# Where the attention stage prepares the next batch, and where its output gate is multiplied in

## The chip, the cores and the metric

The kernel runs on one core of a Trainium2 chip. The metric is the device time of one execution in microseconds; smaller is better. Its engines are named TensorE (PE, with PEld for its weight loads), VectorE (DVE), ScalarE (ACT), GpSimd (POOL) and SyncE (SP, which here only issues transfers). Each runs its own list of instructions in order and waits for the others on semaphores.

## The reference, cut to what matters

Two layers of gated cross attention and feed-forward, each added to x through tanh of a gate. The change touches the third of the four steps, the attention of layer 1, and what stands between it and the second.

```python
x = x + jnp.tanh(g_xattn[0]) * _L0_xattn_ref(_layernorm(x), ctx_2048, mask)
x = x + jnp.tanh(g_ffn[0]) * _L0_ffn_ref(_layernorm(x), norm_w, gate_w, w13, w2, ...)
x = x + jnp.tanh(g_xattn[1]) * _L1_xattn_ref(_layernorm(x), ctx_2048, Wq, Wk, Wv, Wo, ...)
x = x + jnp.tanh(g_ffn[1]) * _L1_ffn_ref(_layernorm(x), ...)

def _L0_ffn_ref(...):            # 32 experts, 4 for each token, plus a shared one
    ...
    routed = jnp.zeros_like(x).at[tok].add(out_slots * flat_w[order][:, None])
    return residual + (routed + shared)

def _L1_xattn_ref(draft_hidden, context_hidden, ...):   # 16 heads, 4 key heads, 128 wide
    ...
    scores = jnp.einsum('bhqd,bhkd->bhqk', q, k) * SCALE
    probs = jax.nn.softmax(scores, axis=-1)
    attn = jnp.einsum('bhqk,bhkd->bhqd', probs, v)
    return attn.transpose(0, 2, 1, 3).reshape(bsz, draft_len, H * HD) @ Wo.T
```

x has 4 batches of 256 tokens of 256 numbers. So the rows of x that attention normalises are ready only when the four expert outputs of each token are combined, weighted and added.

## The kernel before, in words

The program has five stages with a barrier between them: layer 0's cross attention (stage_a), routing of layer 0's experts (stage_b_route), the experts (stage_b_experts), layer 1's attention (stage_c), and layer 1's experts (stage_d). x stays on the core as k.X, eight tiles of 128 tokens, two for each batch.

**Parts.** Products that must be accurate run on TensorE as three passes over a high and a low part of each operand. ScalarE writes the high part as a copy in a rounded type, VectorE subtracts it from the original to get the low part. The attention's weights (k.wall: for each of four key heads 1536 columns of query, key and value weights, WP, and 1024 of output weights, WO) are split this way at the end of stage_b_route, in pieces: ScalarE (L394), VectorE (L528), and a store to the DRAM buffer wparts (L351). Two buffers `parts` alternate; ScalarE may write a piece only when the store of the piece before the last has landed. ScalarE does one piece after each of the sixteen copies of the context's keys and values (L389), with two squares (L373) between. SyncE's last act in the stage is to wait for all stores. Stage_c then fetches the parts of each key head again and again from wparts.

**Attention.** Stage_c walks through 16 units (a batch and a key head), each of 8 tile steps T (two query tiles by four heads), 128 steps and a tail of ten. The order on each engine is written out by hand in its loop `for T in range(LAST)`, as are the delays between the steps. At step T TensorE computes the scores of T + 2 (L892), turns the probabilities of T (L900), multiplies earlier ones with the values (L911) and, every second step, does an output projection (L925); in some steps it projects and turns what unit u + 2 or u + 1 needs (L859, L864, L883). VectorE takes the maximum (maximum, L1141), the low part of the turned probabilities (prob_low, L1147), the low parts of turned keys and queries (turned_lo, L1136), of outputs (o_low, L1152), the inverse of the sums (inverse), and adds the projected output, times that inverse, to x (accumulate, L1170) in odd steps. The norm of queries and keys, by Newton steps on 128x10 numbers (newton, L54 to L77), stands in steps 7, 0 and 1 of a unit. GpSimd rotates queries and keys (rope, L1239 to L1243), scales them by that norm (scale, L1251), computes the values' low part (L1257, L1258), and issues the gathers of expert outputs (L1218).

**Preparing a batch.** `prepare(b, t)` for t from 0 to 14 is VectorE's list for batch b: eight additions of gathered rows to k.Z (add_routed, L1083), x updated by them with the second gate (update_x, L1086), layer norm sums (norm_sums, L1090), statistics (norm_stats, L1095, L1097), three Newton iterations (norm_newton, L54 to L62), and the normalised rows (norm_z, L1108). TensorE's turn_z, ScalarE's z_high and VectorE's z_low (L1112) make the turned high and low parts from them: for batch b in units 4b - 3 and 4b - 2. Before the change, batch 0 is prepared ahead of the loop and batch b + 1 in the first two units of batch b, a piece in each of 15 steps in a row: steps 0 to 14, 32 to 46 and 64 to 78. Gathers of batches 0 and 1 are issued in the head of the stage, those of batch 2 in units 0 and 1, of batch 3 in units 4 and 5.

**The third gate** k.tg[:, 2] (tanh of the attention's gate) is multiplied into the inverse sums, 32 times a 128x4 instruction (L1162).

## Time and profile before

| | |
|---|---|
| runs | 922.03 us median of 3 (918.43 to 924.47) |
| profiled execution | 921.41 us, span 919.7 us, mean granted TensorE clock 0.89 |
| busy share of the span | TensorE 75%, VectorE 67%, ScalarE 46%, GpSimd 43% |
| stage_b_route's end, from 105 to 151 us | VectorE busy 14.65 us, DMA share 0.79 |
| stage_c's head, from 277 to 329 us | TensorE busy 15.58 us, VectorE 17.87 us |
| stage_c's loop, from 329 to 746 us | TensorE busy 373.13 us, VectorE 361.33 us |

The span goes from the first to the last instruction; the rest of the profiled execution's own time lies around it. Busy shares are means over stages. The granted clock is TensorE's, as a share of 2.4 GHz. DMA share is the mean busy share of the sixteen DMA engines.

### The profile page before, as it was taken

What the parts mean: (1) busy time and instruction counts of PE and PEld (TensorE: products, weight loads), DVE (VectorE), ACT (ScalarE), POOL (GpSimd) and SP (SyncE); (2) the same over time, 40 slices, a digit from 0 to 9 for tenths busy, and PEclk for the clock granted to TensorE, in tenths of its full rate; (3) what the DMA queues carried; (4) which work ended last, traced back from release to release, by engine and by line L of the source; (5) the groups of instructions that cost most, each with busy time, mean ns of one, the idle gap of its engine ahead of it and who ended that gap; (6) DMA issues with size and microseconds to landing.
All of it is one profiled execution on the core that took longest, in us unless ns stands there. A gap on an engine that the chain in (4) does not pass through costs nothing. (4 is left out here: it accounts for less than half of the span.)

```text
span 919.7 us, 13142 instructions
## 1 busy us (share of the span) xinstructions
PE 690.1 (75%) x3670; PEld 559.3 (61%) x3670; DVE 617.9 (67%) x1392; ACT 424.0 (46%) x1168; POOL 399.4 (43%) x438
## 2 busy tenths in 40 slices
PE   1137773988890478889888999889999983758994
PEld 1024422766770356677776777777778772648993
DVE  5978522322332468988899889998888977736645
ACT  1003363221220266666656776667777643624421
POOL 1300772232426577755556655455566103640015
PEclk9557797998995678999989999999999995979997
DMA  8364495788768622322344222333301113541423
GB/s 349 130 251 147 160 336 200 252 248 271 250 201 327 249 80 104 107 91 86 121 149 149 81 100 72 127 126 127 125 18 54 47 47 125 169 136 47 124 91 120
DMA packets 72579, 137.89 MB, mean 150 GB/s; under 512 B 6960, under 2 KB 52672, under 8 KB 70976
## 3 DMA queue, kind: packets, MB, share of 16 engines
q1 hardware_dynamic: 64656, 120.96, 38.3%
q0 software_dynamic: 4608, 12.59, 3.9%
q10 hardware_dynamic: 3248, 3.54, 1.1%
q8 instruction: 31, 0.51, 0.2%
q14 instruction: 36, 0.29, 0.1%
HBM read 92.24 MB, written 44.83 MB: 149 GB/s over the span
## 5 line engine op out<-in xcount | busy, mean ns | idle before, releaser
L1009 ACT ACTIVATE prob<-score_bank,neg_max 128x512 f32<-128x512 f32 x128 | 87.5, 684 | 32.9 <-DVE neg_max L1141 32.2
L1141 DVE TENSOR_REDUCE neg_max<-score_bank 128x1 f32<-128x512 f32 x128 | 87.3, 682 | 7.0 <-PE score_bank L892 6.9
L1251 POOL TENSOR_TENSOR roped<-roped,nw_y 128x512 f32<-128x512 f32 (+1 forms) x48 | 42.9, 909 | 100.6 <-DVE nw_y L1077 100.6
L900 PE MATMUL prob_bank<-ident,prob 128*128 128x128 f32 x512 | 77.6, 275 | 2.3 <-DVE probT0l L1147 2.3
L900 PEld LDWEIGHTS prob_bank<-ident,prob 128*128 128x128 f32 x512 | 64.6, 142 | 20.7 <-issue 3.5
L707 DVE TENSOR_TENSOR ehid<-eup,egate 128x256 f32<-128x256 f32 x32 | 13.6, 425 | 85.0 <-ACT egate L686 85.0
L1239 POOL TENSOR_TENSOR rope_c<-raw_q,cos_q 128x512 f32<-128x512 f32 x32 | 41.8, 1307 | 57.7 <-PE pt_bank L883 54.2
L656 PE MATMUL eup<-exT,w 128*128 128x256 f32 x256 | 65.6, 402 | 0.8 <-ACT exT L683 0.6
L1170 DVE SCALAR_TENSOR_TENSOR X<-out_bank,inv,X 128x256 f32<-128x256 f32 x128 | 61.4, 480 | 6.2 <-PE out_bank L925 3.9
L362 POOL DMA_INDIRECT xbuf<-b_h,b_send x32 | 35.7, 1117 | 61.8 <-DVE b_send L503 52.4
L1243 POOL TENSOR_TENSOR roped<-rope_c,rope_s 128x512 f32<-128x512 f32 (+1 forms) x48 | 53.0, 1104 | 3.8
L686 ACT ACTIVATE egate<-eup 128x256 f32<-128x256 f32 x32 | 12.3, 383 | 91.6 <-PE eup L656 91.6
L656 PEld LDWEIGHTS eup<-exT,w 128*128 128x128 f32 x256 | 49.5, 204 | 7.9 <-issue 1.8
L1147 DVE TENSOR_TENSOR probT1l<-prob_bank,probT1h 128x512 fp32r<-128x512 f32 x64 | 44.1, 689 | 14.8 <-ACT probT1h L1015 14.0
L1015 ACT ACTIVATE probT0h<-prob_bank 128x512 fp32r<-128x512 f32 x64 | 38.2, 597 | 28.9 <-PE prob_bank L900 28.1
L1440 POOL DMA_INDIRECT r_raw<-sorted_y,r_slot x16 | 16.4, 1028 | 79.6 <-DMA sorted_y<-ys 75.0
L623 POOL TENSOR_TENSOR ctx_c<-ctx_kv,cos_c 128x512 f32<-128x512 f32 (+1 forms) x8 | 10.1, 1268 | 91.0 <-ACT exT L683 91.0
L1015 ACT ACTIVATE probT1h<-prob_bank 128x512 fp32r<-128x512 f32 x64 | 38.3, 599 | 21.7 <-PE prob_bank L900 20.7
L1147 DVE TENSOR_TENSOR probT0l<-prob_bank,probT0h 128x512 fp32r<-128x512 f32 x64 | 44.0, 687 | 2.7 <-ACT probT0h L1015 1.7
L647 PE MATMUL eturn<-ident,ex 128*128 128x128 f32 x128 | 21.5, 296 | 25.9 <-DMA ex<-xbuf 25.6
L439 PE MATMUL b_ps<-wall,ctxT 128*128 128x512 f32 x64 | 31.9, 647 | 11.6 <-ACT ctx_kv L389 11.5
L987 ACT ACTIVATE squares<-raw_q 128x128 bf16<-128x128 f32 x128 | 37.7, 302 | 0.1
(445 smaller groups left out, 2197.1 us busy)
## 6 DMA issues: line engine op xcount, KB each, us to landing
c_wp<-wparts SPq DMA_DIRECT2D x16, 1536.0 KB, 6.9
c_wo<-wparts SPq DMA_DIRECT2D x16, 1024.0 KB, 5.4
wparts<-b_parts SPq DMA_DIRECT2D x16, 640.0 KB, 3.7
xbuf<-zeros SPq DMA_DIRECT2D x8, 1024.0 KB, 16.3
w<-in_w SPq DMA_DIRECT2D x32, 256.0 KB, 3.7
ex<-xbuf SPq DMA_DIRECT2D x32, 256.0 KB, 4.0
ybuf<-ey SPq DMA_DIRECT2D x32, 256.0 KB, 3.2
wall<-in_attention_w SPq DMA_DIRECT2D x4, 1280.0 KB, 11.0
```

The costliest lines, as they stand in the source:

```text
L362: pool.indirect_dma_start(k.xbuf, bass.IndirectOffsetOnAxis(ap=send[:, n:n + 1], axis=0), h[:, i, :], None, bounds_check=SLOTS - 1, oob_is ...
L656: ins = pe.matmul(up[j % 2][:, m * CAP:(m + 1) * CAP], w13[j][:, c, m * FF0:(m + 1) * FF0], xT[j % 2][:, c, :], start=(c == 0), stop=(c == ...
L900: ins = pe.transpose(prob_bank[T % 2][:, c * P:(c + 1) * P], prob[T % 4][:, c * P:(c + 1) * P], k.ident[:, :])
L987: ins = act.activation(squares[:, i, :], x, ACT.Square, accum_out=ssq[:, i:i + 1])
L1009: act.activation(prob[T % 4][:, :], score_bank[T % 2][:, :], ACT.Exp, bias=neg_max[:, i:i + 1], accum_out=total[:, i:i + 1]).then_inc(m.ex ...
L1015: act.activation(probT[G % 2][0][:, :, T % REP, :], prob_bank[T % 2][:, :].rearrange("p (c q) -> p c q", c=4), ACT.Copy).then_inc(m.prob_h ...
L1141: dve.tensor_reduce(neg_max[:, T % RING:T % RING + 1], score_bank[T % 2][:, :], AX, ALU.max, negate=True).then_inc(m.bias_ready, 1)
L1147: dve.tensor_tensor(probT[G % 2][1][:, :, T % REP, :], prob_bank[T % 2][:, :].rearrange("p (c q) -> p c q", c=4), hi.bitcast(F32), ALU.sub ...
L1170: dve.scalar_tensor_tensor(k.X[:, i, :], out_bank[:, h % 2 * D:(h % 2 + 1) * D], inv[G % 2][:, h:h + 1], k.X[:, i, :], ALU.mult, ALU.add)\
L1239: pool.tensor_tensor(rope_c[:, 0:w, :], x, c, ALU.mult)
L1243: pool.tensor_tensor(roped_x[j][:, :, :], rope_c[:, 0:w, :], rope_s[:, 0:w, :], ALU.add).then_inc(m.roped, 1)
L1251: pool.tensor_tensor(roped_x[j][:, :, :], roped_x[j][:, :, :], nw_y[:, lo:hi].unsqueeze(2).to_broadcast([P, hi - lo, HD]), ALU.mult)\
```

## The change

Three edits. The weights are split in 20 pieces of 512 columns instead of 16 of 640, so that of five pieces of a key head the last two hold output weights alone; in these, ScalarE multiplies the third gate in as the scale of its copy, and VectorE as a scalar of its subtraction. The four pieces more follow behind ScalarE's sixteen copies. The multiplication of the inverse sums by the gate is dropped. And the preparing of batches is laid out anew: batch 1 in the head, batch 2 in the even steps 8 to 36, batch 3 in the even steps 40 to 68.

```diff
-        PIECE = WALL // 4
-        PIECES = 4 * KVH
+        PIECE = WALL // 5
+        PIECES = 5 * KVH
+        OUT_PIECE = WP // PIECE
...
-                sp.wait_ge(parts_stored[j], 8 * PIECES)
+                sp.wait_ge(parts_stored[j], 16 * (PIECES // 2))
...
+            def part_high(n):
+
+                at_least(act, parts_stored[n % 2], 16 * (n // 2))
+                if n % 5 < OUT_PIECE:
+                    act.activation(parts[n % 2][:, 0, :], raw_piece(n), ACT.Copy).then_inc(parts_hi, 1)
+                else:
+                    act.activation(parts[n % 2][:, 0, :], raw_piece(n), ACT.Copy, scale=k.tg[:, 2:3]).then_inc(parts_hi, 1)
...
-                at_least(act, parts_stored[n % 2], 16 * (n // 2))
-                act.activation(parts[n % 2][:, 0, :], raw_piece(n), ACT.Copy).then_inc(parts_hi, 1)
+                part_high(n)
             act.wait_ge(ctx_copied, 2 * NT)
             square(NT * KVH - 2)
             square(NT * KVH - 1)
+            for n in range(2 * NT, PIECES):
+                part_high(n)
...
-                dve.tensor_tensor(parts[n % 2][:, 1, :], raw_piece(n), parts[n % 2][:, 0, :].bitcast(F32), ALU.subtract).then_inc(parts_lo, 1)
+                if n % 5 < OUT_PIECE:
+                    dve.tensor_tensor(parts[n % 2][:, 1, :], raw_piece(n), parts[n % 2][:, 0, :].bitcast(F32), ALU.subtract).then_inc(parts_lo, 1)
+                else:
+                    dve.scalar_tensor_tensor(parts[n % 2][:, 1, :], raw_piece(n), k.tg[:, 2:3], parts[n % 2][:, 0, :].bitcast(F32), ALU.mult, ALU.subtract)\
+                       .then_inc(parts_lo, 1)
...
+        PREPARE = TILES + 7
...
-                    act.wait_ge(m.inv_step, 2 * ((T - RING) // REP + 1))
+                    act.wait_ge(m.inv_step, (T - RING) // REP + 1)
...
-                dve.wait_ge(m.inv_step, 2 * G + 1)
-                dve.tensor_scalar(inv[G % 2][:, :], inv[G % 2][:, :], k.tg[:, 2:3], None, ALU.mult).then_inc(m.inv_step, 1)
...
-            for t in range(TILES + 7):
+            for t in range(PREPARE):
                 prepare(0, t)
+            for t in range(3):
+                prepare(1, t)
             z_low(0)
+            for t in range(3, TILES + 2):
+                prepare(1, t)
             for part in range(3):
                 newton(0, part)
+            for t in range(TILES + 2, PREPARE):
+                prepare(1, t)
...
-                b = u // KVH + 1
-                if b < B and u % KVH < 2 and T % (2 * TILES) < TILES + 7:
-                    prepare(b, u % KVH * TILES + t)
+                for b in range(2, B):
+                    since = T - ((b - 2) * KVH + 1) * TILES
+                    if since >= 0 and since % 2 == 0 and since // 2 < PREPARE:
+                        prepare(b, since // 2)
```

In the orders below a line begins with the line number in its own kernel; the changed one has other numbers from L300 on (L1083 of before is L1098, L1136 is L1151, L1141 is L1156, L1147 is L1162, L1162 of before is gone).

ScalarE at the end of stage_b_route, the last rows before the barrier; ctx_kv is the copy of keys and values, b_ctx_sq the squares, b_parts the high part of a piece. Before:

```order
L389 ACTIVATE ctx_kv<-b_ps 128x512
L373 ACTIVATE b_ctx_sq,ctx_ssq<-ctx_kv 128x128 x2
L394 ACTIVATE b_parts<-wall 128x640
L373 ACTIVATE b_ctx_sq,ctx_ssq<-ctx_kv 128x128 x2
L271 UNCONDITIONAL_BRANCH
```

Now:

```order
L398 ACTIVATE ctx_kv<-b_ps 128x512
L374 ACTIVATE b_ctx_sq,ctx_ssq<-ctx_kv 128x128 x2
L380 ACTIVATE b_parts<-wall 128x512
L374 ACTIVATE b_ctx_sq,ctx_ssq<-ctx_kv 128x128 x2
L380 ACTIVATE b_parts<-wall 128x512 x2
L382 ACTIVATE b_parts<-wall,tg 128x512 x2
L271 UNCONDITIONAL_BRANCH
```

Four more pieces, of 512 columns as all, stand behind the last squares; the last two carry the gate (tg).

VectorE in the head of stage_c, from batch 0's normalised rows to the start of the first normalisation of queries and keys (nw_v); c_got0 and c_got1 are the gathered rows of even and odd batches. Before:

```order
L1108 TENSOR_SCALAR Z<-X,c_mv,c_rstd 128x256 x2
L1112 TENSOR_TENSOR z_part0l<-pt_bank,z_part0h 128x512
L1073 TENSOR_SCALAR nw_v<-ssq 128x10
L54 TENSOR_SCALAR nw_y<-nw_v 128x10
L55 TENSOR_SCALAR nw_y<-nw_y 128x10
```

Now:

```order
L1123 TENSOR_SCALAR Z<-X,c_mv,c_rstd 128x256 x2
L1098 SCALAR_TENSOR_TENSOR Z<-c_got1,share,Z 128x256 x3
L1127 TENSOR_TENSOR z_part0l<-pt_bank,z_part0h 128x512
L1098 SCALAR_TENSOR_TENSOR Z<-c_got1,share,Z 128x256 x5
L1101 SCALAR_TENSOR_TENSOR X<-Z,tg,X 128x256 x2
L1105 BN_STATS c_six<-X 128x6 x2
L1088 TENSOR_SCALAR nw_v<-ssq 128x10
L54 TENSOR_SCALAR nw_y<-nw_v 128x10
L55 TENSOR_SCALAR nw_y<-nw_y 128x10
```

Batch 1's additions, updates and sums moved in on both sides of z_low.

VectorE a little later in the same head, from the end of that normalisation (nw_y) to the first low parts and maxima. Before:

```order
L61 SCALAR_TENSOR_TENSOR nw_t<-nw_t,nw_v 128x10
L62 SCALAR_TENSOR_TENSOR nw_y<-nw_t,nw_y 128x10
L1077 TENSOR_SCALAR nw_y<-nw_y 128x8
L1136 TENSOR_TENSOR kT0l<-prob_bank0,kT0h 128x512
L1136 TENSOR_TENSOR qT0l<-prob_bank1,qT0h 128x512
L1136 TENSOR_TENSOR qT0l<-out_bank,qT0h 128x512
```

Now, from the same place:

```order
L1092 TENSOR_SCALAR nw_y<-nw_y 128x8
L1110 BN_AGGR c_mv<-c_six 128x2 x2
L1112 TENSOR_SCALAR c_var<-c_mv 128x2
L54 TENSOR_SCALAR c_rstd<-c_var 128x2
L55 TENSOR_SCALAR c_rstd<-c_rstd 128x2
L60 TENSOR_TENSOR c_tmp<-c_rstd 128x2
L61 SCALAR_TENSOR_TENSOR c_tmp<-c_tmp,c_var 128x2
L62 SCALAR_TENSOR_TENSOR c_rstd<-c_tmp,c_rstd 128x2
```

Two more iterations and the two instructions of norm_z follow there, and only then the three low parts: batch 1's norm stands ahead of them.

VectorE in steps 8 and 9 of the loop (unit 1), from step 8's last iteration to the sum's inverse (inv0) and beyond. Before:

```order
L62 SCALAR_TENSOR_TENSOR nw_y<-nw_t,nw_y 128x10
L1086 SCALAR_TENSOR_TENSOR X<-Z,tg,X 128x256 x2
L1147 TENSOR_TENSOR probT0l<-prob_bank0,probT0h 128x4x128
L1152 TENSOR_TENSOR oT0l<-o_bank0,oT0h 128x512
L1141 TENSOR_REDUCE neg_max<-score_bank1 128x1
L1160 RECIPROCAL inv0<-total 128x4
L1162 TENSOR_SCALAR inv0<-inv0,tg 128x4
L60 TENSOR_TENSOR nw_t<-nw_y 128x10
L61 SCALAR_TENSOR_TENSOR nw_t<-nw_t,nw_v 128x10
L62 SCALAR_TENSOR_TENSOR nw_y<-nw_t,nw_y 128x10
L1077 TENSOR_SCALAR nw_y<-nw_y 128x8
L1090 BN_STATS c_six<-X 128x6 x2
```

Now:

```order
L62 SCALAR_TENSOR_TENSOR nw_y<-nw_t,nw_y 128x10
L1098 SCALAR_TENSOR_TENSOR Z<-c_got0,share,Z 128x256
L1162 TENSOR_TENSOR probT0l<-prob_bank0,probT0h 128x4x128
L1167 TENSOR_TENSOR oT0l<-o_bank0,oT0h 128x512
L1156 TENSOR_REDUCE neg_max<-score_bank1 128x1
L1175 RECIPROCAL inv0<-total 128x4
L60 TENSOR_TENSOR nw_t<-nw_y 128x10
L61 SCALAR_TENSOR_TENSOR nw_t<-nw_t,nw_v 128x10
L62 SCALAR_TENSOR_TENSOR nw_y<-nw_t,nw_y 128x10
L1092 TENSOR_SCALAR nw_y<-nw_y 128x8
L1162 TENSOR_TENSOR probT0l<-prob_bank1,probT0h 128x4x128
L1156 TENSOR_REDUCE neg_max<-score_bank0 128x1
```

Step 8 holds batch 2's first addition in place of batch 1's update, step 9 neither sums nor the multiplication by the gate.

## Rows read from the trace of the kernel before

**Rows 1.** Busy time by stretch: units 1, 4, 5, 6, 9, 10 of the loop, and unit 3.

```profile
core 0: us, PE busy (x) PEld busy (x) DVE busy (x) ACT busy (x) POOL busy (x), PEclk, DMA share, GB/s
356.55:384.25 27.70, 23.06 (x131) 18.77 (x131) 25.57 (x63) 18.07 (x56) 19.14 (x22) 1.00 0.24 82
413.11:438.71 25.60, 23.94 (x142) 19.96 (x141) 21.08 (x46) 18.09 (x55) 14.19 (x18) 1.00 0.33 116
438.71:465.46 26.75, 24.43 (x142) 20.02 (x141) 24.62 (x53) 18.31 (x56) 15.75 (x19) 1.00 0.32 109
465.46:496.34 30.88, 26.33 (x142) 22.22 (x141) 29.18 (x68) 18.06 (x56) 18.26 (x21) 0.89 0.32 110
496.34:525.15 28.81, 24.55 (x146) 20.38 (x145) 24.42 (x49) 18.68 (x56) 17.07 (x20) 1.00 0.34 119
577.48:605.58 28.10, 24.43 (x142) 20.01 (x141) 26.01 (x66) 18.42 (x56) 14.41 (x18) 1.00 0.30 104
605.58:632.69 27.11, 24.19 (x146) 20.43 (x145) 22.70 (x50) 18.54 (x56) 14.25 (x18) 1.00 0.30 106
```

**Rows 2.** All instructions of line L1083: duration ns min/median/max.

```profile
L1083 DVE SCALAR_TENSOR_TENSOR Z<-c_got,share,Z x32: 476/485/1131, 292.0 to 582.0; 128x256 f32<-128x256 f32 x32
```

**Rows 3.** Timeline of VectorE at stage_b_route's end: start us, us, instruction, idle before.

```profile
106.35 1.55 DVE L528 TENSOR_TENSOR b_parts<-wall,b_parts 128x640 fp32r<-128x640 f32 x2
111.89 0.83 DVE L528 TENSOR_TENSOR b_parts<-wall,b_parts 128x640 fp32r<-128x640 f32 x1 [3.99 <-ACT b_parts L394]
...
138.81 0.83 DVE L528 TENSOR_TENSOR b_parts<-wall,b_parts 128x640 fp32r<-128x640 f32 x1 [2.20 <-ACT b_parts L394]
...
143.83 0.83 DVE L528 TENSOR_TENSOR b_parts<-wall,b_parts 128x640 fp32r<-128x640 f32 x1 [1.93 <-ACT b_parts L394]
...
150.78 0.18 DVE L693 TENSOR_SCALAR ctx_ssq<-ctx_ssq 128x32 f32<-128x32 f32 x1 [3.88 <-PEq L271]
```

**Rows 4.** Busy time by stretch there (columns as in rows 1).

```profile
125.00:130.00 5.00, 3.29 (x8) 1.17 (x7) 1.58 (x2) 3.11 (x12) 4.02 (x4) 1.00 0.94 347
...
140.00:145.00 5.00, 1.30 (x4) 0.23 (x2) 1.65 (x2) 3.60 (x12) 0.00 (x0) 0.98 0.68 262
```

**Rows 5.** DMA issues from 137 to 151 us: KB each, median us to landing.

```profile
wparts<-b_parts SPq DMA_DIRECT2D x5, 640.0 KB, 3.4
```

**Rows 6.** Timeline of VectorE in stage_c's head.

```profile
300.46 0.25 DVE L1095 BATCH_NORM_AGGREGATE c_mv<-c_six 128x2 f32<-128x6 f32 x2
...
303.12 0.74 DVE L1108 TENSOR_SCALAR Z<-X,c_mv,c_rstd 128x256 f32<-128x256 f32 x2
305.69 0.69 DVE L1112 TENSOR_TENSOR z_part0l<-pt_bank,z_part0h 128x512 fp32r<-128x512 f32 x1 [1.84 <-ACT z_part0h L963]
315.70 1.05 DVE L1073 TENSOR_SCALAR nw_v<-ssq 128x10 f32<-128x10 f32 x1 [9.32 <-ACT squares L987]
...
321.88 0.17 DVE L1077 TENSOR_SCALAR nw_y<-nw_y 128x8 f32<-128x8 f32 x1
324.58 0.69 DVE L1136 TENSOR_TENSOR kT0l<-prob_bank,kT0h 128x512 fp32r<-128x512 f32 x1 [2.53 <-ACT kT0h L1001]
```

**Rows 7.** Timeline of GpSimd there; five instructions stand between these, without a gap.

```profile
322.13 2.61 POOL L1251 TENSOR_TENSOR roped<-roped,nw_y 128x256 f32<-128x256 f32 x3 [1.33 <-DVE nw_y L1077]
...
327.70 0.73 POOL L1243 TENSOR_TENSOR roped<-rope_c,rope_s 128x256 f32<-128x256 f32 x1
```

**Rows 8.** Timeline of GpSimd and VectorE in unit 2.

```profile
388.10 0.74 POOL L1240 TENSOR_TENSOR rope_s<-raw_q,sin_q 128x256 f32<-128x256 f32 x1
...
388.24 0.67 DVE L54 TENSOR_SCALAR nw_y<-nw_v 128x10 int32<-128x10 int32 x1
...
389.60 1.29 POOL L1243 TENSOR_TENSOR roped<-rope_c,rope_s 128x512 f32<-128x512 f32 x1
389.80 1.12 DVE L61 SCALAR_TENSOR_TENSOR nw_t<-nw_t,nw_v 128x10 f32<-128x10 f32 x1
```

**Rows 9.** Timeline of VectorE in unit 3, step 5.

```profile
433.67 1.17 DVE L1162 TENSOR_SCALAR inv<-inv,tg 128x4 f32<-128x4 f32 x1
```

**Rows 10.** Timeline of TensorE in unit 3.

```profile
423.76 0.44 PE L883 MATMUL pt_bank<-ident,kv_in 128*128 128x128 f32 x2 [0.27 <-POOL roped L1251]
```

6 lines of the change are left out of this document (3 added, 3 removed).

## The prediction

> **What bounds the kernel now.** I read the page first, then cut the span into stages, then the attention stage into its sixteen units (one batch and one key head each, eight tile steps), and last the instructions of the engines that wait. The page's busy shares (the table above) are an average over stages with different limits, so each edit has to be priced in its own stage.
>
> In the attention's loop, cut at the exponential of each unit's first tile, a unit without any combination or norm work takes 25.60 us with TensorE busy for 23.94 of it (the stretch from 413.11) [rows 1]; units 7, 11, 12 and 13 are the same within 0.04 us. There TensorE is the bound, with 1.7 us of gaps. The units in which VectorE prepares the next batch are longer: 27.70 for unit 1, 26.75 and 30.88 for units 4 and 5, 28.10 for unit 9 (unit 8 is as unit 4), and the followers of 5 and 9, which turn the prepared rows, 28.81 and 27.11 [rows 1]. VectorE is busy 22.7 to 29.2 us in them and often what TensorE waits for. In unit 5 the granted clock also fell to 0.89, after TensorE had waited for VectorE. What the preparing costs is thus not its busy time (eight additions of 485 ns [rows 2], two updates, two sums, twelve small steps, two norm instructions, some 10 us a batch) but the excess over 25.6 us.
>
> Two other stretches matter. The end of the routing stage is a ring of two buffers: ScalarE writes the high part of a piece, VectorE the low part, a store empties the buffer, then ScalarE may fill it again. The last low part ends at 146.90 and the next stage starts at 150.78 [rows 3], nothing lies beside it: this ring is the path. The head of the attention stage is a serial chain through all engines, VectorE idle for 9.3 us inside it, waiting for ScalarE's squares [rows 6].
>
> **Term 1, the pieces of the attention weights: 16 of 640 become 20 of 512.** The bytes stay the same, the round trips of each buffer go from 8 to 10. A round trip is the distance of every second low part: 5.54 us at the start (106.35 to 111.89), 5.02 at the end (138.81 to 143.83) [rows 3]. Before 136 us GpSimd's scatters share the DMA engines, which stand at 0.94 and 347 GB/s; later the share is 0.68 [rows 4]. By bytes alone a crowded trip would shrink to 0.8 x 5.54 = 4.4 us; if only the engine parts shrink, to 5.25. I take 4.8, nearer to the bytes because the DMA engines are nearly full. A quiet trip: 128x512 instead of 128x640 saves about 0.3 us on the two engines (0.83 to 0.69 for the low part), and of the landing, 3.4 us for 640 KB [rows 5], between nothing and a fifth (0.7); half of that gives 4.4. There are now nine trips from the first to the last low part of a buffer: 6.5 x 4.8 + 2.5 x 4.4 = 42.2, so 106.35 + 42.2 = 148.5, plus 1.9 to the other buffer's (2.2 now, estimated down), 0.7 for it and 3.5 until the stage ends (3.88 now): 154.6 against 150.78. ScalarE's copies and squares between the pieces fit into its waits, as now. **+3.5 us**, from +0.8 (all by bytes) to +8 (engine parts only). That eight of the twenty now carry the gate (a multiply in an instruction that is issued anyway) costs nothing to 0.06 us each, read from 485 ns for 256 columns with a scalar from memory [rows 2].
>
> The Trainium skill's page "DMA: Bandwidth & Descriptors", in "Anatomy of one DMA", fits a transfer as about 2.0 us plus its bytes at 436 GB/s (for GpSimd's path); by that 640 KB take 3.5 us, near the row's 3.4, and 512 KB 3.2, so smaller pieces save 0.3 us a trip and not a fifth. By this rule the trips are 5.0 and 4.4 to 4.5 us, the term is about 5 us, and the whole forecast 920. This is the rule that speaks against the change.
>
> **Term 2, the head.** Batch 1's preparing now stands in VectorE's head. Three additions stand ahead of the low part of batch 0's rows: from 303.86 they take 1.5 us and end at 305.4, before ScalarE is ready for that low part at 305.69 [rows 6]; behind VectorE wait TensorE's projections. Five additions, two updates and two sums follow in the idle 9.3 us, 4.4 us of work plus a wait for the last gathers: they end, by my estimate, between 312 and 315, before the squares at 315.70. Both are hidden; if the last gathers are 2 us later, 1 us comes out. Not hidden is what stands behind the first normalisation: norm_stats, the three iterations and the two norm instructions, sixteen instructions, are ahead of turned_lo(0, 0). For batch 0 the same piece took from 300.46 to 303.86, 3.4 us, with GpSimd only issuing. Now it starts at 322.05, when GpSimd starts its scalings at 322.13 and computes until 328.43 [rows 6, 7]. What a small VectorE instruction on SBUF costs beside GpSimd shows in unit 2: 0.67 us at 388.24, ended with GpSimd's own of 388.10, and 1.12 at 389.80, ended with the one of 389.60, instead of 0.17 [rows 8]: about one gets through per GpSimd instruction. Nine of those run until 328.43, three or four small ones and the norms are left: the block ends at about 329.6. turned_lo(0, 0) had started at 324.58 after an idle of 2.53; it is 5.1 us late, but three of them now run back to back, so the first score is about 4.5 late. Without collisions it would be 322.05 + 3.4, 0.9 late, and 0.4 at the score. I take **+4 us**, bounds +0.4 and +5.1.
>
> **Term 3, the loop.** (a) The multiplication by the gate is gone, 32 times 0.20 us, or 1.1 us where it collided with GpSimd as at 433.67 [rows 9]. At that place VectorE waits afterwards anyway, so the 1.1 us are worth nothing in a steady unit. The other one of each unit stands ahead of the last iteration of the norm of queries and keys, for which GpSimd's scaling and then TensorE wait 0.27 us [rows 10]; that wait shrinks by 0.2. Thirteen units and the end of the loop: 3.0 us, between 1 and 4.
>
> (b) Batch 1 leaves units 0 and 1. Unit 1's excess is 2.1 us, of which 0.6 is a collision of its small steps that stays; in unit 0 one addition stands on VectorE's path and TensorE waits for it, 0.5 to 1. Together 2.3 us, between 1 and 3.
>
> (c) Batches 2 and 3 are spread over every second step of units 1 to 4 and 5 to 8. Their excess now is 1.15 + 5.28 (units 4, 5), 1.15 + 2.50 (units 8, 9), and of units 6 and 10, whose first steps the two norm instructions delay, 0.4 and 0.9: 11.4 us [rows 1]. Even steps hold neither an accumulation nor a turned low part, so three of four pieces fall in idle time. The fourth falls at a unit's step 0, just ahead of the norm that GpSimd and TensorE wait for: four additions (0.5), two pairs of updates (0.9), two iterations (0.6), 5 us in all, of which I count 4. In unit 5 GpSimd's gathers still push its rope onto VectorE's norm; I leave 2.3 us of its 5.28. Net 5.1 us, between 2.5 and 9.4. The waits that this adds: the first addition at step 8 needs gathers that GpSimd issues late in unit 0 and that land, by my estimate, about when VectorE arrives; behind it would stand a low part and a maximum.
>
> Loop: 3.0 + 2.3 + 5.1 = **-10.4 us**, bounds -4.5 and -16.4.
>
> **Sum.** The profiled execution took 921.41 us, 1.7 more than its span of 919.7, and 0.6 less than the median of 922.03. 921.4 + 3.5 + 4 - 10.4 = **918.5 us**. A measurement of this kernel tells about 1% (9 us) from no change.
>
> **Rivals.** *The ring keeps its trip time* (slower side). If a trip is ruled by landing and waiting, not by bytes, ten trips cost what two more of 5.0 to 5.5 us cost: +8 to +10.5 instead of +3.5, with the rest as forecast 923 to 925.5. For it: the quiet trips with a third of the DMA share free are only a tenth shorter than the crowded ones. Against: 0.94 of the engines busy. It decides from a trip of 5.0 us in both stretches (nine of them make the term +7), where the change stops paying. *The head runs free*: the norm of batch 1 takes its 3.4 us, as for batch 0; 918.5 - 3 = 915.5. For it: the scalings have never been seen beside such steps. Against: ropes and value parts stand among the nine. The Trainium skill's page "SBUF — State Buffer", in "SBUF: two separate sides", has the port that VectorE and GpSimd share held for a whole instruction by whichever starts first; by it the scalings block too and this rival fails. *The loop falls back to 25.6 everywhere*: collisions and the clock's fall in unit 5 vanish as VectorE is earlier, loop -16, total 913. Against: the gathers stay at their places. *The loop gains little*: step 0 and step 8 hold up what the odd steps give back, loop -4.5, total 924.
>
> **How the numbers follow.** Forecast 0.42, the ring 0.13, free head 0.18, full loop 0.15, little loop 0.12. The range goes from 910 (full loop with a free head) to 926 (ring at its dearest). Faster by over 1% is below 912.8: the full loop in part, and with a free head, 0.17. Slower by over 1% is above 931.3: ring and little loop together, 0.04. The rest, 0.79, is within 1%.
>
> **What would show it.** Right: low parts of one buffer 4.4 to 4.8 us apart and the experts' stage 3 to 4 us later; in the head small steps of 0.6 to 1 us behind the first normalisation and turned_lo(0, 0) 4 to 5 us after its old distance; units 9 and 11 to 13 at 25.4 us, units 3 and 7 at or above 25.6, units 4 and 8 at 25.8 to 26.2. Wrong: trips of 5 us, a head at its old length, a unit 5 still at 30 us, or a wait for the gathers at step 8 of over 1 us.

## Result and profile after

The changed kernel takes 923.27 us, median of 20 runs (920.96 to 929.57), against 919.94 us (914.10 to 926.82, 20 runs) before. The ratio is 1.005, 95% interval 1.0029 to 1.0071: 4.6 us slower, between 2.7 and 6.5. The forecast was 918.5, 2.9 us faster than its base. So it moved the other way, within 1%.

One profiled execution of either kernel, cut at four places:

| | before | after | change | forecast |
|---|---|---|---|---|
| ring: first low part of a piece to the next stage's first VectorE instruction | 44.43 | 48.32 | +3.9 | +3.5 |
| from there to the end of the first norm of queries and keys | 171.27 | 171.28 | 0 | 0 |
| head: from there to the first exponential | 6.69 | 11.21 | +4.5 | +4 |
| loop: first exponential of unit 0 to that of unit 15 | 402.28 | 398.92 | -3.4 | -10.4 |
| from there to the end of the span | 188.68 | 188.19 | -0.5 | in the loop's term |

(The sum of these is 4.5; the first low part itself began 1.4 us later.) The ring and the head came near their forecast, and the loop with the end gave back 3.9 of 10.4 us. The equal times of the second row are chance: over the sixteen kernels profiled here that stretch took 163.0 to 171.3 us.

**The ring.** VectorE at stage_b_route's end in the changed kernel, which answers to [rows 3]:

```profile
140.66 0.75 DVE L541 SCALAR_TENSOR_TENSOR b_parts<-wall,tg,b_parts 128x512 fp32r<-128x512 f32 x1 [1.61 <-ACT b_parts L382]
...
145.16 0.69 DVE L539 TENSOR_TENSOR b_parts<-wall,b_parts 128x512 fp32r<-128x512 f32 x1 [1.68 <-ACT b_parts L380]
...
151.77 0.75 DVE L541 SCALAR_TENSOR_TENSOR b_parts<-wall,tg,b_parts 128x512 fp32r<-128x512 f32 x1 [1.33 <-ACT b_parts L382]
156.10 0.18 DVE L707 TENSOR_SCALAR ctx_ssq<-ctx_ssq 128x32 f32<-128x32 f32 x1 [3.58 <-PEq L271]
```

A trip of one buffer is 145.16 - 140.66 = 4.50 us here. Of eighteen trips the first two are 4.98 and 6.06 and one is 5.09, the others are 4.44 to 4.79. The multiply by the gate (L541) costs 0.75 against 0.69 us. Over the whole ring a store lands 0.6 us sooner (issues on the page of the profile, before and now):

```profile
wparts<-b_parts SPq DMA_DIRECT2D x16, 640.0 KB, 3.7
wparts<-b_parts SPq DMA_DIRECT2D x20, 512.0 KB, 3.1
```

**The head.** VectorE behind the first norm of queries and keys, and GpSimd beside it, which answer to [rows 6, 7]:

```profile
327.21 0.17 DVE L1092 TENSOR_SCALAR nw_y<-nw_y 128x8 f32<-128x8 f32 x1
327.29 0.24 DVE L1110 BATCH_NORM_AGGREGATE c_mv<-c_six 128x2 f32<-128x6 f32 x2
327.56 0.54 DVE L1112 TENSOR_SCALAR c_var<-c_mv 128x2 f32<-128x2 f32 x1
328.13 0.97 DVE L54 TENSOR_SCALAR c_rstd<-c_var 128x2 int32<-128x2 int32 x1
329.13 0.97 DVE L55 TENSOR_SCALAR c_rstd<-c_rstd 128x2 int32<-128x2 int32 x1
...
334.19 0.73 DVE L1123 TENSOR_SCALAR Z<-X,c_mv,c_rstd 128x256 f32<-128x256 f32 x2
334.84 0.68 DVE L1151 TENSOR_TENSOR kT0l<-prob_bank,kT0h 128x512 fp32r<-128x512 f32 x1
```

```profile
327.46 2.61 POOL L1271 TENSOR_TENSOR roped<-roped,nw_y 128x256 f32<-128x256 f32 x3 [1.33 <-DVE nw_y L1092]
...
333.02 0.72 POOL L1263 TENSOR_TENSOR roped<-rope_c,rope_s 128x256 f32<-128x256 f32 x1
```

GpSimd computes from 327.46 to 333.74 without a gap, and the small steps of batch 1's norm take up to 0.97 us; the one of 329.13 ends at 330.10, GpSimd's third scaling at 330.07. VectorE had waited 4.56 us for the squares ahead of this norm, so batch 1's additions, updates and sums were hidden. The low part of the turned keys starts 7.46 us after the first norm's end (334.84 - 327.38) instead of 2.53.

**The loop.** Busy time by stretch in the changed kernel, units 1, 3, 4, 5, 6, 9 and 10, which answers to [rows 1] (columns: length, then busy us and instructions of TensorE, its weight loads, VectorE, ScalarE, GpSimd, granted clock, DMA share, GB/s):

```profile
366.01:393.10 27.09, 22.84 (x131) 18.85 (x131) 22.64 (x44) 17.86 (x55) 19.46 (x22) 1.00 0.25 88
422.66:449.19 26.53, 24.36 (x142) 20.02 (x141) 22.41 (x56) 18.31 (x55) 14.20 (x18) 1.00 0.32 112
449.19:476.39 27.20, 24.34 (x142) 20.02 (x141) 22.45 (x52) 18.30 (x55) 15.37 (x19) 1.00 0.31 108
476.39:505.74 29.35, 25.32 (x142) 21.34 (x141) 24.55 (x48) 18.06 (x55) 18.30 (x22) 0.94 0.34 114
505.74:535.33 29.59, 24.83 (x146) 20.45 (x145) 25.09 (x49) 18.57 (x56) 17.28 (x21) 1.00 0.34 117
589.06:614.39 25.33, 23.95 (x142) 19.99 (x141) 19.74 (x44) 18.09 (x55) 14.21 (x18) 1.00 0.34 113
614.39:640.33 25.94, 24.50 (x146) 20.37 (x145) 20.35 (x45) 18.68 (x56) 14.20 (x18) 1.00 0.33 112
```

A unit without any preparing is now 25.33 us (unit 9; 11 to 13 are the same) against 25.60: the dropped multiplication. But units 3 and 4 hold only every second piece and stand 1.20 and 1.87 us above that; unit 4 held a piece in each step before and stood 1.15 above its 25.60. VectorE in unit 3 shows what the pieces stand beside (step 0 of the unit begins at 426.92):

```profile
424.00 0.99 DVE L1183 SCALAR_TENSOR_TENSOR X<-out_bank,inv,X 128x256 f32<-128x256 f32 x2
424.91 0.94 DVE L1088 TENSOR_SCALAR nw_v<-ssq 128x10 f32<-128x10 f32 x1
...
426.92 0.69 DVE L1162 TENSOR_TENSOR probT1l<-prob_bank,probT1h 128x512 fp32r<-128x512 f32 x1
...
428.73 0.88 DVE L1101 SCALAR_TENSOR_TENSOR X<-Z,tg,X 128x256 f32<-128x256 f32 x2
429.52 0.68 DVE L1162 TENSOR_TENSOR probT0l<-prob_bank,probT0h 128x512 fp32r<-128x512 f32 x1
...
434.18 0.88 DVE L1105 BATCH_NORM_STATS2 c_six<-X 128x6 f32<-128x256 f32 x2
...
438.85 0.69 DVE L1156 TENSOR_REDUCE neg_max<-score_bank 128x1 f32<-128x512 f32 x1 [0.37 <-PE score_bank L907]
439.46 0.24 DVE L1110 BATCH_NORM_AGGREGATE c_mv<-c_six 128x2 f32<-128x6 f32 x2
```

From 424.00 to 438.48, steps 7, 0, 1, 2 and 3, VectorE stands idle nowhere: it has the norm of queries and keys, three accumulations and a low part of outputs there, and the pieces of steps 0 (L1101) and 2 (L1105) lengthen that run. The piece of step 4 (L1110) comes when it already waits for TensorE. In unit 3 of the kernel before, which holds no piece, VectorE first waits 0.28 us in step 3:

```profile
425.08 0.69 DVE L1136 TENSOR_TENSOR kT0l<-pt_bank,kT0h 128x512 fp32r<-128x512 f32 x1 [0.28 <-ACT kT0h L1001]
```

The exponentials of the changed kernel tell where unit 3 loses its time. The third and the sixth of unit 3, then the third and the sixth of unit 11:

```profile
428.24 0.69 ACT L1024 ACTIVATE prob<-score_bank,neg_max 128x512 f32<-128x512 f32 x1 [1.47 <-DVE neg_max L1156]
...
438.67 0.68 ACT L1024 ACTIVATE prob<-score_bank,neg_max 128x512 f32<-128x512 f32 x1
...
645.91 0.69 ACT L1024 ACTIVATE prob<-score_bank,neg_max 128x512 f32<-128x512 f32 x1 [1.49 <-DVE neg_max L1156]
...
655.12 0.68 ACT L1024 ACTIVATE prob<-score_bank,neg_max 128x512 f32<-128x512 f32 x1
```

They lie 10.43 us apart in unit 3 and 9.21 in unit 11, and the other distances are equal: all of the 1.20 us is lost there. TensorE waits in that stretch of unit 3 for two things for which it does not wait in unit 11: 0.4 us for GpSimd's scaled rows, which need the norm that the piece of step 0 stands ahead of, and 0.2 us for the low part of the keys, behind the piece of step 2. The other 0.6 us are not traced to a wait.

### The profile page after: what moved, and what is told of

Same layout as the page of the kernel before. It is cut to its first block and busy times, and to the rows that moved or that the text cites. A ratio compares the mean times of both kernels' runs of the same rounds, so it can differ in the third digit from the quotient of the medians.

```text
span 925.7 us, 13115 instructions
## 1 busy us (share of the span) xinstructions
PE 690.1 (75%) x3670; PEld 558.5 (60%) x3670; DVE 605.5 (65%) x1364; ACT 425.6 (46%) x1172; POOL 398.5 (43%) x438
## 5 line engine op out<-in xcount | busy, mean ns | idle before, releaser
L1156 DVE TENSOR_REDUCE neg_max<-score_bank 128x1 f32<-128x512 f32 x128 | 87.5, 684 | 14.6 <-PE score_bank L907 14.5
L1162 DVE TENSOR_TENSOR probT1l<-prob_bank,probT1h 128x512 fp32r<-128x512 f32 x64 | 44.1, 689 | 25.4 <-ACT probT1h L1030 24.8
L1162 DVE TENSOR_TENSOR probT0l<-prob_bank,probT0h 128x512 fp32r<-128x512 f32 x64 | 43.9, 686 | 4.5 <-ACT probT0h L1030 3.8
L661 PEld LDWEIGHTS eturn<-ident,ex 128*128 128x128 f32 x128 | 15.9, 149 | 41.7 <-DMA ex<-xbuf 39.9
```

Of the source, the lines that this page charges most:

```text
L661: ins = pe.transpose(turned[j % 2][:, n * P:(n + 1) * P], x[j % RB][:, n % 2, (n // 2) * P:(n // 2) * P + P], k.ident[:, :])
L1156: dve.tensor_reduce(neg_max[:, T % RING:T % RING + 1], score_bank[T % 2][:, :], AX, ALU.max, negate=True).then_inc(m.bias_ready, 1)
L1162: dve.tensor_tensor(probT[G % 2][1][:, :, T % REP, :], prob_bank[T % 2][:, :].rearrange("p (c q) -> p c q", c=4), hi.bitcast(F32), ALU.sub ...
```

## Experiments

All numbers of a loop are from one profile each; "ring", "head" and "loop" are the stretches of the first table. Ratios are to runs of the kernel before on the same chip.

**1. The gate alone.** Everything of the preparing as before; sixteen pieces, two of 768 and two of 512 columns for each key head (lines against the changed kernel).

```diff
-        PIECE = WALL // 5
-        PIECES = 5 * KVH
...
+        CUTS = (0, WP // 2, WP, (WP + WALL) // 2, WALL)
+        PIECES = 4 * KVH
...
+                b = u // KVH + 1
+                if b < B and u % KVH < 2 and T % (2 * TILES) < PREPARE:
+                    prepare(b, u % KVH * TILES + t)
```

> The kernel before with the gate alone moved: 16 pieces per ring as before, but cut as 768, 768, 512, 512 columns so that the last two of a key head are the output weights and carry the gate; the multiplication in the loop is dropped; all of the combination and norm stays where it was before. My reading of the two traces, that the dropped multiplication is worth 0.27 us a unit whatever else a unit holds, expects the loop (exponential of unit 0 to that of unit 15) at 402.3 - 3.6 = 398.7 us, units 3, 7, 11 to 13 at 25.33, and the total at 3.6 below before. The rival, that the shorter units of the changed kernel come from the spreading, expects these units at 25.6 and a total within 1 us of before. For the ring both expect the length of before within 1 us, since there are again eight trips to a buffer: trips of large pieces near 5.6, of small near 4.8.

914.97 us, ratio 0.9958 (0.9925 to 0.9991), by it 3.9 us faster than before. Ring 45.12, head 6.69, loop 400.77, that is 1.5 below before and not 3.6. Units 3, 7 and 11 to 13 are at 25.33 to 25.36, so the 0.27 us per steady unit are the multiplication's. But units 0 and 1 took 28.85 and 28.37 instead of 27.81 and 27.70, and 5 and 6 0.3 more each. Whether the edit does that is not shown: run 2, whose loop is the code of before, has 26.76 and 28.40 in units 0 and 1. The stretches of this profile add up to about 1 us of gain without the experts' stage, the timed runs say 3.9 with an interval from 0.8 to 6.9.

**2. The pieces alone.** The kernel before with its pieces cut finer and nothing else.

```diff
-        PIECE = WALL // 4
-        PIECES = 4 * KVH
+        PIECE = WALL // 5
+        PIECES = 5 * KVH
```

> The kernel before with 20 pieces of 512 columns in place of 16 of 640 and nothing else: no gate in them, the multiplication stays in the loop. If the pieces cost what the two traces differ by, the stretch from the first low part to the experts' stage is 48.3 us against 44.4, low parts of one buffer 4.5 to 4.7 apart, and the total 3.9 above before. The rival, that a part of these 3.9 us comes from the multiply in eight of the twenty low parts or from another run's state of the DMA engines, expects under 3 us.

922.98 us, ratio 1.006 (1.0029 to 1.0092), by it 5.5 us slower. Ring 47.80 against 44.43, trips behind the first two 4.42 to 5.02, loop 402.58 against 402.28. The pieces cost 3.4 to 3.9 us in the profiles, and the multiply in them nearly nothing.

**3. Batches 2 and 3 back in a row, 4. batch 1 back in units 0 and 1.** Each undoes one half of the move in the changed kernel. They set two readings of the loop against each other: by density, which is the prediction's, a piece costs because it follows another in the next step; by place, it costs by the step of the unit at which it stands.

```diff
-                for b in range(2, B):
-                    since = T - ((b - 2) * KVH + 1) * TILES
-                    if since >= 0 and since % 2 == 0 and since // 2 < PREPARE:
-                        prepare(b, since // 2)
+                b = u // KVH + 1
+                if 2 <= b < B and u % KVH < 2 and T % (2 * TILES) < PREPARE:
+                    prepare(b, u % KVH * TILES + t)
```

```diff
-            for t in range(3):
-                prepare(1, t)
...
-            for t in range(3, TILES + 2):
-                prepare(1, t)
...
-            for t in range(TILES + 2, PREPARE):
-                prepare(1, t)
...
+                if T < PREPARE:
+                    prepare(1, T)
```

> The changed kernel with batches 2 and 3 back in a row (one piece at each step of two units, as before), batch 1 still in the head, 20 pieces, gate in the weights. Theory of the place (what a piece costs depends on the step of the unit at which it stands, not on how many stand in a row; two units of disturbed early steps are cheaper than four): loop 1 to 1.5 us shorter than in the changed kernel, units 3 and 7 back at 25.33, unit 4 near 26.4, unit 5 near 30.6, total 1 below the changed kernel. Theory of density, the prediction's: loop 5 us longer than in the changed kernel.

> The changed kernel with batch 1's combination and norm back in units 0 and 1, one piece at each step, and nothing of it in the head; batches 2 and 3 still in every second step. If the head's tail costs what the traces differ by, the first exponential comes 6.7 us after the end of the first normalisation instead of 11.2 (4.5 earlier), units 0 and 1 are together 1.0 longer, or up to 1.5 as batch 2's first pieces share steps 8 to 14 with it, and the total is 3 to 3.5 below the changed kernel. The rival, that the head's loss is only seen there because something later has slack, expects no change in the total; the prediction's pricing (4 in the head, 2.3 in the units) expects 1.7 below.

In a row: 920.16 us, ratio 1.0019 (0.9990 to 1.0047); loop 396.90, 2.0 shorter than in the changed kernel; units 1, 3 and 7 at 25.17, 25.36 and 25.36, units 2 and 6 at 29.30 and 29.35, 4 and 8 at 26.5, 5 at 30.96, 9 at 27.60. By density the loop should have been 5 us longer. Head back: 918.94 us, ratio 1.0008 (0.9981 to 1.0034); head 6.69 again, loop 404.00, 5.1 longer. Units 0 and 1 took 3.7 us more, not 1.0 to 1.5. With the run of the gate alone the loops make a square:

| loop, gate dropped in all four | batch 1 in units 0, 1 | batch 1 in the head |
|---|---|---|
| batches 2, 3 in a row | 400.77 | 396.90 |
| batches 2, 3 in every second step | 404.00 | 398.92 |

Spreading lengthens the loop in both columns, by 3.2 and 2.0 us; taking batch 1 out shortens it in both rows, by 3.9 and 5.1, about what the head pays for it (4.5). These are single profiles. Of the 2.0 us, 1.9 lie in unit 1 (27.09 against 25.17), and run 9 has 27.35 there with the work of run 3; from unit 3 on the two loops are equal. So this pair shows that spreading gave none of the forecast 5.1 us back, and not that it costs. The timed runs put the row 2.8 us below the changed kernel, within their intervals.

**5. Pieces at steps 3 to 6 only, 6. at steps 7, 0, 1, 2 only.** Two placements of the same pieces in the changed kernel.

```diff
                     since = T - ((b - 2) * KVH + 1) * TILES
-                    if since >= 0 and since % 2 == 0 and since // 2 < PREPARE:
-                        prepare(b, since // 2)
+                    piece = 4 * (since // TILES) + t - 3
+                    if since >= 0 and 3 <= t < 7 and piece < PREPARE:
+                        prepare(b, piece)
```

```diff
+                    since = T + 1 - ((b - 2) * KVH + 2) * TILES
+                    piece = 4 * (since // TILES) + (t + 1) % TILES
+                    if since >= 0 and (t + 1) % TILES < 4 and piece < PREPARE:
+                        prepare(b, piece)
```

> The changed kernel with the pieces of batches 2 and 3 only at steps 3 to 6 of their units (units 1 to 4 and 5 to 8), none at steps 7, 0, 1, 2, where VectorE also has the norm of queries and keys. All else as changed. Theory of the place: units 3, 4, 7 and 8 all at 25.33 within 0.1 (they are at 26.53 and 27.20 in the changed kernel, together 6.1 us above), unit 1 1 to 2 us shorter, units 2 and 6 still at about 29.3, since that is the gathers; loop at 391 us within 1.5, against 398.9. Theory of density (what costs is that pieces stand in successive steps): four in a row of every eight cost more than every second one, loop at 398 or more.

> The opposite of the run at steps 3 to 6: the same pieces of batches 2 and 3 only at steps 7, 0, 1 and 2 of a unit. Theory of the place: every piece costs, four adds of 0.49 and up make a unit 2 us longer, the updates and iterations the like, loop at 403 to 409 us. Theory of density: the same as for steps 3 to 6, within 1 us of that run's loop.

Late steps: 915.40 us, ratio 0.9975 (0.9941 to 1.0010), loop 394.67. Early steps: 932.78 us, ratio 1.0177 (1.0130 to 1.0225), loop 413.36. Unit 4 of either, in this order; the late one holds two iterations and the norm at steps 3 to 5, the early one sums, statistics and two iterations at steps 0, 1, 2 and 7:

```profile
444.79:470.14 25.35, 23.96 (x142) 19.95 (x141) 22.39 (x52) 18.06 (x55) 15.40 (x19) 1.00 0.32 116
```

```profile
441.83:472.98 31.15, 26.04 (x142) 21.21 (x141) 24.04 (x56) 18.44 (x55) 15.34 (x19) 0.95 0.27 95
```

Units 3, 4, 7, 8 and 9 are all at 25.34 to 25.37 with late pieces: they cost nothing. The early ones cost more than I had priced. The pieces follow each other step by step in both runs, so by density they should cost the same; the loops differ by 18.7 us and the median times by 17.4. What the late run missed of its forecast (391) is in units 1 and 2, 27.30 and 30.75 long.

**7. Gathers behind the last rope.** One edit on GpSimd, against the long units 2, 5 and 6.

```diff
-                b = u // KVH + 2
-                if b < B and u % KVH < 2:
-                    for n in range(TOP0):
-                        gather(b, u % KVH * TOP0 + n)
                 if u + 2 < UNITS:
                     rope(u + 2, 2)
+                b = u // KVH + 2
+                if b < B and u % KVH < 2:
+                    for n in range(TOP0):
+                        gather(b, u % KVH * TOP0 + n)
```

> The changed kernel with one edit on GpSimd: the four gathers of units 0, 1, 4 and 5 are issued behind the last rope of the unit, not ahead of it. In the changed kernel and in all variants so far units 2 and 6 are near 29.3 although little or nothing of the combination stands in them, against 25.33. Theory: the gathers (four of 1.3 us) push the last rope of a unit onto the first iterations of the norm, whose small VectorE instructions then take 0.6 to 1.7 us instead of 0.17; with the gathers in GpSimd's idle time behind the rope units 2 and 6 fall to 25.5 to 26.5 and unit 5 by 1 us or more, loop at 387 to 392. Rival: the gathers themselves hold VectorE's small instructions up just as much; then units 2 and 6 stay above 28.5 and the loop within 2 us of 398.9.

930.55 us, ratio 1.0161 (1.0112 to 1.0210), loop 411.32: 12.4 us longer where I expected 7 to 12 shorter. The mechanism was there and another wait took its place. VectorE in unit 2, its norm beside the gathers:

```profile
391.60 0.17 DVE L54 TENSOR_SCALAR nw_y<-nw_v 128x10 int32<-128x10 int32 x1
...
400.21 0.48 DVE L1098 SCALAR_TENSOR_TENSOR Z<-c_got,share,Z 128x256 f32<-128x256 f32 x1 [5.21 <-DMA c_got<-ybuf,fetch]
```

The small steps fell to 0.17 us, but the addition at step 16 now comes before its gathers have landed, 5.21 us early; with three more such waits it is 18.1 us in the loop:

```profile
DVE Z L1098 <- DMA c_got<-ybuf,fetch: 18.1, 4, 5.2
```

**8. The head's tail in unit 0.** Batch 1's statistics, iterations and norm out of the head.

```diff
-            for t in range(TILES + 2, PREPARE):
-                prepare(1, t)
...
+                if T in (3, 4, 5, 6, 11):
+                    prepare(1, TILES + 2 + (3, 4, 5, 6, 11).index(T))
```

> The changed kernel with the five last pieces of batch 1 (statistics, three iterations, norm) taken out of the head and put at steps 3, 4, 5, 6 and 11 of the loop; its additions, updates and sums stay in the head's idle time. If the head's 4.5 us are these sixteen instructions beside GpSimd's scalings, the first exponential comes 6.7 to 6.9 us after the end of the first normalisation instead of 11.2, and units 0 and 1 together grow by less than 1; total 3.5 to 4.5 below the changed kernel. Rival: the head's loss was hidden or comes back in unit 0, which starts with fuller buffers in the changed kernel; then unit 0 grows by 2 to 4 us and the total stays within 1.

918.93 us, ratio 1.0022 (1.0000 to 1.0044). The head is 6.69 us again, so its 4.5 us were these sixteen instructions. Unit 0 grew from 27.42 to 31.94 and unit 1 fell from 27.09 to 24.85: 2.3 us net came back. By the ratios it is 2.6 us below the changed kernel, where 3.5 to 4.5 were expected. The iteration put at step 4 met GpSimd's scaling of 346.93 and rope of 347.93:

```profile
347.12 0.88 DVE L54 TENSOR_SCALAR c_rstd<-c_var 128x2 int32<-128x2 int32 x1
348.03 1.21 DVE L55 TENSOR_SCALAR c_rstd<-c_rstd 128x2 int32<-128x2 int32 x1
```

**9. Late steps a unit later, 10. the same with the gathers behind the rope.** `((b - 2) * KVH + 1)` in run 5 becomes `((b - 2) * KVH + 2)`; run 10 adds the edit of run 7.

> As the run at steps 3 to 6, but batches 2 and 3 begin a unit later (units 2 to 5 and 6 to 9); gathers stay ahead of the last rope. In the run at steps 3 to 6 units 1 and 2 took 27.30 and 30.75, against 25.17 and 29.30 where they held none of these pieces. Theory of the place plus the gathers: units 3, 4, 7, 8, 9 at 25.33; unit 1 at 25.2, unit 2 at 29.5, units 5 and 6 at 29.3 as now since their excess is the gathers' alone; loop at 391, 3.5 below that run. Rival: pieces at steps 3 to 6 are cheap only where GpSimd is not busy; then units 5 and 9 show it, loop at 394 or more.

> The same with the gathers behind the last rope. With gathers behind the rope and the pieces in every second step, small steps in unit 2 fell to 0.17 us, but the addition at step 16 stood 5.21 us waiting for its gathers, and the loop came out at 411.3. Here no addition stands at steps 7 to 2 and the first comes at step 19, when the gathers have landed. Theory that the push of the rope onto the norm makes units 2, 5 and 6 long: they fall from about 29.3 to 25.5 to 26.5, loop at 380 to 383, total 14 to 18 below the changed kernel although head and pieces are as there. Rival: the gathers' time on GpSimd now delays its scalings and TensorE instead; then units 2, 5, 6 stay above 28, loop at 388 or more.

Run 9: one time of 913.24 us, loop 394.31, 3.3 above what I expected: units 1 and 2 took 27.35 and 30.55, against 25.17 and 29.30 in run 3. Unit 1 holds none of these pieces in either, so they had no part in its 2.2 us; unit 2 holds four here and none in run 3, and what they cost there, where ropes collide too, is not separated. GpSimd and VectorE there:

```profile
386.75 1.00 POOL L1239 DMA_INDIRECT c_got<-ybuf,fetch  x1 [0.30 <-issue]
387.77 1.29 POOL L1260 TENSOR_TENSOR rope_c<-raw_q,cos_q 128x512 f32<-128x512 f32 x1
389.01 0.75 POOL L1261 TENSOR_TENSOR rope_s<-raw_q,sin_q 128x256 f32<-128x256 f32 x1
```

```profile
387.44 1.67 DVE L1088 TENSOR_SCALAR nw_v<-ssq 128x10 f32<-128x10 f32 x1
389.14 0.66 DVE L54 TENSOR_SCALAR nw_y<-nw_v 128x10 int32<-128x10 int32 x1
```

Run 10: 900.57 us, ratio 0.9859 (0.9820 to 0.9899), loop 379.58. Units 1, 2, 5 and 6 fell to 24.43, 25.96, 25.33 and 25.93. The same place of unit 2 there, with the gathers beside it:

```profile
387.07 1.04 POOL L1239 DMA_INDIRECT c_got<-ybuf,fetch  x1 [0.16 <-issue]
```

```profile
386.98 0.17 DVE L54 TENSOR_SCALAR nw_y<-nw_v 128x10 int32<-128x10 int32 x1
387.18 0.17 DVE L55 TENSOR_SCALAR nw_y<-nw_y 128x10 int32<-128x10 int32 x1
```

By pushing a rope onto the norm the gathers thus cost the loop 14.7 us (394.31 - 379.58; 12.7 by the times, that of run 9 being one), and the kernels before and after have them at that place.

**11. All together.** Run 10 with the pieces of run 1 and batch 1's tail at steps 3, 11, 12, 13 and 14.

> All that the runs point to in one kernel: 16 pieces of 768 and 512 columns with the gate in the output weights; batch 1's additions, updates and sums in the head's idle time and its tail at steps 3, 11, 12, 13 and 14; batches 2 and 3 at steps 3 to 6 of units 2 to 5 and 6 to 9; gathers behind the last rope. Against the run before in this list: ring 3 us shorter (45.1 against 48.1), head 4.5 shorter (6.7 against 11.2), units 0 and 1 together 0 to 1.5 longer. Total 5.5 to 7.5 us below that run, about 20 below before. Rival: these gains do not add up as the dropped multiplication's did not (1.5 of 3.6 us in the run of the gate alone); then the total is within 3 us of that run's.

891.23 us, ratio 0.9760 (0.9718 to 0.9803), 22 us faster than before. Ring 44.38, head 6.69, loop 379.27: here the gains add up: 8.7 us below run 10 in these three stretches, 9.3 by the times.

**12. Every second step, 13. in a row, both with the gathers behind the rope and a unit later.** The two placements without the gathers' part.

```diff
-                    since = T - ((b - 2) * KVH + 1) * TILES
+                    since = T - ((b - 2) * KVH + 2) * TILES
                     if since >= 0 and since % 2 == 0 and since // 2 < PREPARE:
                         prepare(b, since // 2)
```

```diff
+                    since = T - ((b - 2) * KVH + 2) * TILES
+                    if 0 <= since < PREPARE:
+                        prepare(b, since)
```

> The changed kernel's placement (every second step), begun a unit later, with the gathers behind the last rope. With pieces at steps 3 to 6 the same kernel has its loop at 379.6 and every steady unit at 25.33. Theory of the place: units 4 and 8 at 26.5, 5 and 9 at 27.2, units 3 and 7 (additions at steps 0, 2, 4, 6) at 26.5, loop at 379.6 + 5 to 7 = 385 to 387. Theory of density: the odd steps between give back what the pieces take, loop within 1.5 us of 379.6.

> One piece at each step from the first step of units 2 and 6 on, as in the kernel before but a unit later, with the gathers behind the last rope. Theory of the place: the two units of additions cost 1.15 each, the two with updates and norm 2.3 each, and units 4 and 8 a few tenths: loop at 379.6 + 6 to 8, that is within 2 us of the run with every second step. Theory of density: 5 us or more above the run with every second step.

One time each, 911.54 and 909.06 us. Loops 389.66 and 386.60, against 379.58 at steps 3 to 6. Run 12, units 3 and 5, and run 13, units 2, 3 and 5:

```profile
411.46:437.78 26.32, 24.27 (x142) 20.03 (x141) 21.82 (x48) 18.27 (x56) 14.39 (x18) 1.00 0.31 112
464.34:491.56 27.22, 24.36 (x142) 20.02 (x141) 22.43 (x52) 18.31 (x55) 18.19 (x22) 1.00 0.36 126
```

```profile
386.46:413.54 27.08, 24.85 (x146) 20.43 (x145) 23.81 (x52) 18.60 (x56) 18.77 (x22) 1.00 0.36 124
413.54:441.11 27.57, 24.41 (x142) 20.02 (x141) 25.44 (x64) 18.45 (x55) 14.21 (x18) 1.00 0.31 109
466.61:491.97 25.36, 23.97 (x142) 19.97 (x141) 19.75 (x44) 18.10 (x56) 18.26 (x22) 1.00 0.38 137
```

Every second step loses 1.0 to 1.9 us in each of eight units, a row 1.1 (unit 2, which is 25.96 with pieces at steps 3 to 6) and 2.2 in half as many, with a few tenths behind. The spread is 3.1 us dearer, and here the gathers push no rope onto the norm: units 2 to 5 agree with units 6 to 9 within 0.1 us, so this is the firm one of the three comparisons. Counted by step: of a batch's fifteen pieces eight stand at steps 0 and 2 when spread, seven at steps 7, 0, 1, 2 when in a row. That is 0.63 us for each of sixteen pieces and 0.50 for each of fourteen.

**14. Three buffers in the ring.** Run 11 with 20 pieces of 512 columns in three buffers.

```diff
-        parts = [sb(f"b_parts{j}", [P, 2, PIECE], F32R) for j in range(2)]
+        parts = [sb(f"b_parts{j}", [P, 2, PIECE], F32R) for j in range(3)]
...
```

> The run with all together, but with 20 pieces of 512 columns in three buffers instead of 16 in two. With two buffers the ring took 48.1 us for 20 pieces (trips of 4.6) and 44.4 to 45.1 for 16. If the round trip of a buffer sets the stretch, three pieces fit in a trip and the ring falls to 34 to 40 us; total 4 to 10 us below the run with all together. Rival: the DMA engines, shared with the scatters (0.94 busy) set it; then trips grow to 6.5 or more and the ring stays at 44 or above.

889.39 us, ratio 0.9700 (0.9642 to 0.9757), the fastest here, 28 us below before. Ring 40.40: 7.7 us shorter than with two buffers, not the 8 to 14 expected. Against run 11 the ring is 4.0 us shorter, and the kernel 5.5 us faster by the ratios. The stretches of [rows 4] in this run:

```profile
125.00:130.00 5.00, 5.00 (x13) 2.24 (x12) 2.08 (x3) 4.86 (x18) 3.78 (x5) 1.00 0.99 357
140.00:145.00 5.00, 0.00 (x0) 0.00 (x0) 1.50 (x2) 1.44 (x2) 0.00 (x0) 0.50 0.85 324
```

With two buffers the trip sets the ring; with three the DMA engines are at 0.99 and set it in part.

## Why the prediction went wrong

**Term 1 (+3.5) held.** The ring grew by 3.9 us, in the run of the pieces alone by 3.4. (The prediction's own sum, 154.6 - 150.78, is 3.8.) Trips of 4.8 and 4.4 were forecast; behind the first two, 4.6 to 4.8 and 4.5 came. The Trainium skill's page "DMA: Bandwidth & Descriptors", in "Anatomy of one DMA", saves 0.3 us a store by its fit, by which the prediction estimated trips of 5.0. Here the stores landed 0.6 sooner (3.7 and 3.1 us), so the measurement stands between that fit and the ring's own proportions. The rival of an unchanged trip is out.

**Term 2 (+4) held, mechanism and size.** 4.5 us, and they went with the tail in run 8. That the scalings hold small steps up as ropes do, which the rival of a free head denied, is seen at 330.10 and 330.07. The Trainium skill's page "SBUF — State Buffer", in "SBUF: two separate sides", has the port that the two engines share held for a whole instruction by whichever starts first. The trace agrees where a small step ends with a scaling, at 330.10 beside 330.07.

**Term 3a (-3.0)** was right at its root, 0.27 us in each steady unit. The loop of the run of the gate alone gave half of the term, -1.5; what took the rest in units 0, 1, 5 and 6, the edit or the difference between two profiles, stays open.

**Term 3b (-2.3)** was too small by the profiles: 3.9 and 5.1 (of the 5.1, 3.7 in units 0 to 2). How much too small stays open. The medians of the runs put the changed kernel 3.9 us above run 4 (ratios 1.005 and 1.0008), which leaves the loop 0.6 of gain, and their intervals are 2 to 3 us wide on either side; the units in which gathers and ropes collide differ by 2 us between kernels with the same work in them (unit 1 in runs 3 and 9).

**Term 3c (-5.1) is the step that failed:** "Even steps hold neither an accumulation nor a turned low part, so three of four pieces fall in idle time." Spreading gave nothing back in any of three comparisons: it cost 3.1 us in the firm one (12 against 13), 3.2 between runs 1 and 4 and 2.0 between run 3 and the changed kernel, these two with the scatter of units 0 to 2 in them. A step has no idle time of its own. VectorE works on what is queued, and from step 7 to step 3 it is behind TensorE without a gap; whether a step holds one instruction more or less there does not decide, since its gap is filled by what is late from the step before. Steps 0 and 2 lie inside that run, 4 and 6 behind it, so two of four pieces were free, not three. How much of a piece's price comes by VectorE's backlog and how much by the norm's delay is not separated: unit 3 shows a wait of either kind. (Step 3 is the run's end: what stands there only shortens the wait behind it, as run 5 shows.) And the kernel before had no more pieces in that run than the changed one: seven of fifteen a batch against eight. The excess of unit 4 before [rows 1, 2] said this already: 1.15 us for eight additions of 485 ns, 3.9 us together, so most of them cost nothing. I read it as the price of pieces in a row and gave the odd steps credit for giving it back.

The second half of the same error: I left 2.3 of unit 5's 5.28 us of excess to the gathers and counted the rest, and 0.4 of unit 6, to the preparing. Units 5 and 6 kept 29.35 and 29.59 with less preparing in them, and unit 2 was 29.3 with none at all (run 3). Runs 9 and 10, which differ in the gathers' place alone, have them at 29.33 and 29.39, and at 25.33 and 25.93: their excess was the gathers'.

Of the total: 3.9 + 4.5 - 3.9 makes 4.5 us, and the timed ratio says 4.6. That they agree so closely is luck, as single profiles differ by more. Of the prediction's own signs of being wrong, a unit 5 still at 30 us nearly came, with 29.35.

## What to carry to other kernels

Before spreading work over steps, find in the trace the run of steps in which the engine never waits, and count how many pieces stand inside it before and after; only a piece that leaves it is a gain. Look for what a long stretch still holds when the suspected work is absent: here units without any preparing were as long, and moving the gathers behind a rope was worth 14.7 us in the profiles, more than all that was forecast for the loop. Such a move needs its consumers moved too, or the collision comes back as a wait.
